# Attention and MLP block: transposes of the probabilities behind the keys' remainder, weighted sums two heads late and ahead of the scores, one round trip per head, early queries and keys in plain fp32

### What is the reference?

```python
q = jnp.einsum('bpd,hde->bphe', x, W_Q) + b_Q
k = jnp.einsum('bpd,hde->bphe', x, W_K) + b_K
v = jnp.einsum('bpd,hde->bphe', x, W_V) + b_V
scores = jnp.einsum('bqhe,bkhe->bhqk', q, k) / ATTN_SCALE
scores = jnp.where(causal, scores, IGNORE)
attn = jax.nn.softmax(scores, axis=-1)
z = jnp.einsum('bkhe,bhqk->bqhe', v, attn)
out = jnp.einsum('bqhe,hed->bqd', z, W_O) + b_O
...
x = x + _layernorm(_L0_attn_ref(_layernorm(x, axis=-1), ...), axis=-1)
x = x + _layernorm(_L0_ffn_ref(_layernorm(x, axis=-1), ...), axis=-1)
```

### What was edited?

- Step order on TensorE: queries and keys of head n+1, output projection of head n-3, weighted sum z of head n-2, scores of head n+1, and then, in every fourth step, the values. Each head's z and output projection come one step later than before. VectorE writes z's remainder behind the masking of the scores.
- VectorE transposes the probabilities of head n behind the remainders of both the queries and the keys of head n+1.
- Both sequences' transposed probabilities of a head make one round trip: one store and four loads, where there were two stores and eight loads of half the size. One activation and one subtraction split them, where there were two of each.
- Scores of each sequence's first 128 queries are one fp32 product of 128x128 from unsplit copies, which ScalarE writes from PSUM beside the split parts, instead of two fp32r products whose partial results VectorE added. VectorE's remainder of the queries covers only the late half, and one addition per sequence is gone from the masking.
- The reciprocals of a head's sums are one instruction behind z's remainder; the layer norms' parts sit behind the values or behind that reciprocal.
- The unpacking of the 4-bit weights moves from 6 pieces per chunk to 7 in each chunk but the first; its scaling moves from VectorE to GpSimd, its loads and stores from ScalarE's queue to SyncE's.
- In the change-over to the MLP two more gate and up products are started early, and the MLP's banks and intermediate tiles are assigned anew.

```diff
     last = STEPS_ALL - 1
     if n == last:
-        return [("gu", 0), ("T", n), ("pT", n - 1), ("out", n - 2), ("z", n - 1), ("gu", 1)]
+        return [("gu", 0), ("T", n), ("out", n - 3), ("z", n - 2), ("pT", n - 1), ("gu", 1)]
     if n == last + 1:
-        return [("out", n - 2), ("pT", n - 1), ("z", n - 1), ("gu", 2), ("out", n - 1)]
-    plan = [("q", n + 1), ("T", n), ("k", n + 1)]
+        return [("out", n - 3), ("z", n - 2), ("pT", n - 1), ("gu", 2), ("out", n - 2),
+                ("z", n - 1), ("gu", 3), ("out", n - 1)]
+    plan = [("q", n + 1), ("k", n + 1), ("T", n)]
+    if n % HEADS == HEADS - 2:
+        plan += [("xT", 0)]
+    if n > 2:
+        plan += [("out", n - 3)]
+    if n % HEADS == HEADS - 2:
+        plan += [("xT", 1)]
+    if n > 1:
+        plan += [("z", n - 2)]
     if n > 0:
         plan += [("pT", n - 1)]
-    if n % HEADS == HEADS - 2:
-        plan += [("xT", 0)]
-    if n > 1:
-        plan += [("out", n - 2)]
-    if n % HEADS == HEADS - 2:
-        plan += [("xT", 1)]
-    plan += [("scores", n + 1)]
-    if n > 0:
-        plan += [("z", n - 1)]
-    if n % HG == 0:
-        plan += [("v", t) for t in range(TT)]
-    return plan
+    values = [("v", t) for t in range(TT)] if n % HG == 1 else []
+
+    return plan + (values + [("scores", n + 1)] if n == 1 else [("scores", n + 1)] + values)
 
 
 STEPS = [(n, kind, m) for n in range(STEPS_ALL + 1) for kind, m in step_plan(n)]
+
+
+def vector_steps():
+
+    for n in range(STEPS_ALL + 1):
+        plan = step_plan(n)
+        if n > 1 and ("scores", n + 1) in plan:
+            plan.remove(("z", n - 2))
+            plan.insert(plan.index(("scores", n + 1)) + 1, ("z", n - 2))
+        yield from ((n, kind, m) for kind, m in plan)
...
-        self.q_both = [sb(f"qT{i}", [P, 2, CHUNK], F32R) for i in range(2)]
-        self.k_both = [sb(f"kT{i}", [P, 2, CHUNK], F32R) for i in range(2)]
-        self.qT = [[q[:, s, :] for s in range(2)] for q in self.q_both]
-        self.kT = [[k[:, s, :] for s in range(2)] for k in self.k_both]
+
+
+        self.qT = [[sb(f"qT{i}_{s}", [P, 2, P], F32R) for s in ("hi", "lo")] for i in range(2)]
+        self.kT = [[sb(f"kT{i}_{s}", [P, CHUNK], F32R) for s in ("hi", "lo")] for i in range(2)]
+        self.q_early = [sb(f"q_early{i}", [P, 2, P]) for i in range(2)]
+        self.k_early = [sb(f"k_early{i}", [P, 2, P]) for i in range(2)]
...
-        self.pT = [[sb(f"pT{b}_{s}", [P, SEQ], F32R) for s in ("hi", "lo")] for b in range(2)]
-
-
-        self.turned = [sb(f"turned{b}", [P, 4, 3, 32]) for b in range(2)]
-        self.back = [[sb(f"back{i}{b}", [P, 4, 3, 32]) for b in range(2)] for i in range(2)]
+
+
+
+        self.pT = [sb(f"pT_{s}", [P, 2, 2, P], F32R) for s in ("hi", "lo")]
+        self.turned = sb("turned", [P, 4, 3, 2, 32])
+        self.back = [sb(f"back{i}", [P, 4, 3, 2, 32]) for i in range(2)]
...
+        sp.wait_ge(s.turned, 2 * n + 2)
+        if n >= 2:
+            sp.wait_ge(s.back, 64 * (n - 1))
+        sp.dma_start(turned_v[i].rearrange("a i k c -> (a i) k c"),
+                     mem.turned[:].rearrange("p k u b j -> p k (u b j)")).then_inc(s.sent, 16)
         if n >= 2:
             sp.wait_ge(s.full, nth(("z", n - 2)))
-        for b in range(2):
-            sp.wait_ge(s.sent[b], 16 * (n + 1))
-            for k in range(4):
-                sp.dma_start(mem.back[i][b][32 * k:32 * k + 32].rearrange("p a u j -> p a (u j)"),
-                             turned_v[i][b][:, :, k].rearrange("a i c -> i a c")
-                             ).then_inc(s.back[b], 16)
+        sp.wait_ge(s.sent, 16 * (n + 1))
+        for k in range(4):
+            sp.dma_start(mem.back[i][32 * k:32 * k + 32].rearrange("p a u b j -> p a (u b j)"),
+                         turned_v[i][:, :, k].rearrange("a i c -> i a c")).then_inc(s.back, 16)
...
+    def queries(n, i, bank, bias):
+        by_half = bank.rearrange("p (b r e) -> p b r e", r=2, e=P)
+        full(n, mem.qT[i][0][:], by_half[:, :, 1, :], bias)
+        act.activation(mem.q_early[i][:], by_half[:, :, 0, :], ACT.Identity,
+                       bias=bias).then_inc(s.hi, 1)
...
+    def keys(n, i, bank, bias):
+        by_half = bank.rearrange("p (b r e) -> p b r e", r=2, e=P)
+        full(n, mem.kT[i][0][:], bank, bias)
+        act.activation(mem.k_early[i][:], by_half[:, :, 0, :], ACT.Identity,
+                       bias=bias).then_inc(s.hi, 1)
...
+                keys(count, h % 2, bank, mem.bias_k[:, h:h + 1])
+                for pair in pairs_of_step(n):
+                    weights_hi(pair)
+                done = piece_of_step(n - 1) if n else None
+                if done is not None:
+                    w4_hi(done)
...
-        bank, q, k, k_both = mem.ubank[u % UB], mem.qT[i], mem.kT[i], mem.k_both[i]
-        o = b * SEQ
-        nc.tensor.matmul(bank[:].rearrange("p (r e) -> p r e", e=P)[:, 0:4:3, :],
-                         q[0][:, o:o + P], k_both[:, :, o:o + P],
-                         start=True, stop=False, skip_group_check=True)
-        nc.tensor.matmul(bank[:, 0:P], q[1][:, o:o + P], k[0][:, o:o + P],
-                         start=False, stop=True, skip_group_check=True)
-        three(bank[:, P:384], [p[:, o + P:o + SEQ] for p in q],
...
+        bank, o = mem.ubank[u % UB], b * SEQ
+        nc.tensor.matmul(bank[:, 0:P], mem.q_early[i][:, b, :], mem.k_early[i][:, b, :],
+                         start=True, stop=True)
+        three(bank[:, P:384], [p[:, b, :] for p in mem.qT[i]],
+              [p[:, o:o + SEQ] for p in mem.kT[i]], True, True).then_inc(s.scores, 1)
...
-        chain.add(dve.tensor_tensor(pr[:, 0:P], bank[:, 384:512], mem.mask[:, P:SEQ], ALU.add))
-        for lo, hi, part, added in ((P, 384, 1, mem.mask[:]), (0, P, 0, pr[:, 0:P])):
-            if part == 0:
-                dve.wait_ge(s.dve, chain.value)
+        if u >= 2:
+            dve.wait_ge(s.turned, u - 1)
+        for lo, hi, part, mask in ((0, P, 0, mem.mask[:, P:SEQ]), (P, 384, 1, mem.mask[:])):
             last = dve.tensor_tensor_reduce(
...
+    def invert_sums(n, i):
+        dve.wait_ge(s.exp, 2 * n + 2)
+        dve.reciprocal(mem.rsum[i][:], mem.sums[i][:]).then_inc(s.rsum, 1)
...
+    X1_AT = {(5, "end"): (0, 1, 2), (9, "end"): (3, 4, 5, 6)}
+    NEXT_AT = {(10, "sum"): (0,), (12, "sum"): (1, 2), (13, "end"): (3, 4)}
...
+    def scaled(n):
+        pool.wait_ge(s.spread, n + 1)
+        if n:
+            pool.wait_ge(s.w4_stored, n * 32)
+        pair = mem.spread[:].bitcast(F16).rearrange("p (w r) -> p r w", r=2)
+        chain.add(pool.tensor_scalar(mem.scale[:], mem.scale[:], 16384.0, 1.0, ALU.mult, ALU.mult))
+        pool.wait_ge(s.pool, chain.value)
+        for r in range(2):
+            last = pool.tensor_tensor(mem.w4[:, r, :], pair[:, r, :], mem.scale[:], ALU.mult)
+        last.then_inc(s.w4, 1)
...
+            normalise(m, m % 2)
+            for pair in pairs_of_step(n):
+                weights_lo(pair)
+            piece = piece_of_step(n - 1) if n else None
+            if piece is not None:
+                scaled(piece)
```

More of the change, by code:

```diff
@@ L46, with piece_of_step @@
 FIRST_PAIRS = 4
+def piece_of_step(n):
+    c, j = n // HEADS, n % HEADS
+    if c and j in W4_SLOTS:
+        piece = (c - 1) * len(W4_SLOTS) + W4_SLOTS.index(j)
+        return piece if piece < PIECES else None
+    return None
 def pairs_of_step(n):
@@ L136, in full_places @@
             key = full_key(n, kind, m)
-            if key == LAST_Z:
+            if kind == "z" and n == STEPS_ALL:
                 at = place["z", m - 1] + FB
@@ L235, in __init__ @@
         self.act_v = [rows[:, i * CHUNK:(i + 1) * CHUNK] for i in range(2)]
-        self.iT = [*self.qT, *self.kT]
+        self.iT = [*([p[:] for p in k] for k in self.kT), *([p[:, i, :] for p in self.v]
+                                                            for i in range(2))]
         def bank(name, shape):
@@ L243, in __init__ @@
         self.obank = [bank(f"obank{i}", [P, 2, D]) for i in range(2)]
[L245 to L248, removed]
+        self.gbank = [*(self.fbank[GATES[i] % FB] for i in range(2)), self.fbank[bank_of(LAST_Z)]]
+        self.hbank = [self.ubank[(2 * STEPS_ALL - UB + i) % UB] for i in range(3)]
     def parts_of(self, pair):
@@ L292, in __init__ @@
         self.probs = sem("probs_ready")
-        self.turned = [sem(f"probs{b}_turned") for b in range(2)]
-        self.sent = [sem(f"turned{b}_stored") for b in range(2)]
-        self.back = [sem(f"turned{b}_back") for b in range(2)]
+        self.turned = sem("probs_turned")
+        self.sent = sem("turned_stored")
+        self.back = sem("turned_back")
         self.pT_hi = sem("pT_hi")
@@ L343, in mlp_plan @@
     if c == 0 and j < 2:
-        ahead = [("gu", 3)] if j == 0 else []
+        ahead = []
     if j == NT - 3:
@@ L353, with slot, before_in_slot, load_program @@
 MLP_STEPS = [(c, j, kind, m) for c in range(NCH) for j in range(NT) for kind, m in mlp_plan(c, j)]
-def slot(m):
```

(117 more changed lines are left out.)

162 lines of the change are left out of this document (66 added, 96 removed).

### Where does the old version spend its time?

How to read it: one execution, slowest core, us unless ns; L and a number is a source line. 1 busy time by engine, 2 the same in 40 slices (tenths; PEclk the granted TensorE clock), 3 DMA queues, 4 the chain that set the end, 5 groups by cost and what they waited for, 6 DMA issues and landing times.

```text
span 1744.5 us, 29181 instructions
## 1 busy us (share of the span) xinstructions
PE 1618.9 (93%) x9600; PEld 1408.5 (81%) x9600; DVE 1161.0 (67%) x3424; ACT 919.2 (53%) x2305; POOL 678.2 (39%) x1049
## 2 busy tenths in 40 slices
PE   5988999999999999999999999899999999999997
PEld 4777888887887888877888788777888888888886
DVE  3677776677677667777767767765565565655654
ACT  3666555555555555555555555553444444444443
POOL 3665333344344334434334433333333333333332
PEclk9999999999999999999999999999999999999999
DMA  3555344344334434434434434655000100100000
GB/s 109 155 168 146 106 116 134 94 119 136 98 111 140 118 94 136 124 99 112 135 96 119 136 107 142 178 155 188 24 25 13 37 25 13 35 27 13 25 21 17
DMA packets 244567, 167.80 MB, mean 96 GB/s; under 512 B 156224, under 2 KB 238272, under 8 KB 244416
## 3 DMA queue, kind: packets, MB, share of 16 engines
q1 hardware_dynamic: 217152, 147.04, 29.4%
q10 hardware_dynamic: 27264, 18.89, 3.5%
HBM read 94.53 MB, written 71.30 MB: 95 GB/s over the span
## 4 chain that ended last, share of the span: by engine, by line
PE 55%; DVE 25%; ACT 11%; issue 4%; DMA 2%; SPq 1%; POOL 0%; ACTq 0%; DVEq 0%; POOLq 0%
PE fbank L595 9%; PE fbank L597 9%; PE fbank L596 9%; DVE turned L935 6%; PE ubank L595 5%; PE ubank L597 4%; PE ubank L596 4%; DVE kT L771 4%; ACT probs L478 4%; PE obank L597 4%; PE obank L595 4%; PE obank L596 4%; ACT probs L476 3%; DVE probs L781 3%; DVE zT_lo L771 3%
## 5 line engine op out<-in xcount | busy, mean ns | idle before, releaser
L1085 POOL TENSOR_TENSOR pT_lo<-back,pT_hi 128x256 fp32r<-128x256 f32 x256 | 183.3, 732 | 384.3 <-ACT pT_hi L548 383.8
L1056 POOL TENSOR_SCALAR probs<-probs,rsum 128x128 f32<-128x128 f32 (+1 forms) x512 | 216.5, 437 | 272.2 <-DVE rsum L788 267.4
L595 PE MATMUL fbank<-xnT_hi,weights 128*128 128x512 f32 x768 | 313.5, 408 | 1.4 <-DVE xnT_lo L769 1.4
L597 PE MATMUL fbank<-xnT_hi,weights 128*128 128x512 f32 x768 | 303.8, 396 | 0.0
L596 PE MATMUL fbank<-xnT_lo,weights 128*128 128x512 f32 x768 | 303.8, 396 | 0.0
L476 ACT ACTIVATE probs<-probs,nmax 128x128 f32<-128x128 f32 x256 | 101.1, 395 | 256.0 <-DVE nmax L781 254.3
L597 PEld LDWEIGHTS fbank<-xnT_hi,weights 128*128 128x128 f32 x768 | 144.9, 189 | 35.6
L595 PEld LDWEIGHTS fbank<-xnT_hi,weights 128*128 128x128 f32 x768 | 145.2, 189 | 28.5 <-DVE xnT_lo L769 1.8
L596 PEld LDWEIGHTS fbank<-xnT_lo,weights 128*128 128x128 f32 x768 | 145.3, 189 | 26.5
L620 PE MATMUL ubank<-kT,qT 128*128 128x256 f32 x256 | 85.7, 335 | 87.0 <-DVE kT L771 87.0
L499 ACT ACTIVATE w_raw<-fbank 128x512 f32<-128x512 f32 x88 | 52.5, 597 | 191.9 <-PE fbank L597 191.9
(11 more groups left out here) (113 smaller groups left out, 4810.3 us busy)
## 6 DMA issues: line engine op xcount, KB each, us to landing
turned_scratch<-turned SPq DMA_DIRECT2D x256, 192.0 KB, 2.2
back<-turned_scratch SPq DMA_DIRECT2D x1024, 48.0 KB, 1.9
w_raw<-in_w_pairs SPq DMA_DIRECT2D x32, 256.0 KB, 2.9
w_hi_scratch<-w_hi ACTq DMA_DIRECT2D x48, 128.0 KB, 1.7
w_lo_scratch<-w ACTq DMA_DIRECT2D x48, 128.0 KB, 2.0
weights<-w_hi_scratch SPq DMA_DIRECT2D x8, 768.0 KB, 4.4
weights<-w_lo_scratch SPq DMA_DIRECT2D x8, 768.0 KB, 7.0
x_in<-in_x SPq DMA_DIRECT2D x8, 512.0 KB, 3.8
```

Source lines behind the costliest of these rows:

```text
L595: nc.tensor.matmul(out, a[0], b[0], start=start, stop=False, skip_group_check=skip)
L597: return nc.tensor.matmul(out, a[1], b[0], start=False, stop=stop, skip_group_check=skip)
L1056: last = pool.tensor_scalar(pr[:, lo:hi], pr[:, lo:hi], mem.rsum[i][b][:, part:part + 1], 1.0, ALU.mult, ALU.mult)
L1085: pool.tensor_tensor(lo[:].rearrange("p (u a j) -> p u a j", a=4, j=32), mem.back[m % 2][b][:, :, 0:2, :].rearrange("p a u j -> p u a j"), ...
```

### What were the times without the change?

| | |
|---|---|
| median of 3 runs | 1753.22 us (1748.05 to 1753.93) |
| profiled execution, its own time | 1746.33 us |
| its span in the trace | 1744.5 us |
| PE / PEld busy | 1618.9 us (93%) / 1408.5 us (81%) |
| DVE / ACT / POOL busy | 1161.0 (67%) / 919.2 (53%) / 678.2 us (39%) |
| granted TensorE clock, mean | 0.994 |
| DMA | 167.80 MB, 96 GB/s mean |
| chain that ended last | PE 55%, DVE 25%, ACT 11%, issue 4%, DMA 2% |

### Did it help?

Change in run time: -4.7%.

The changed kernel took 1668.41 us (median of 4 runs, 1665.76 to 1672.13) beside 1753.06 us for the kernel before: a ratio of 0.9526, 95% interval 0.9503 to 0.9549, 85 us less.

What follows compares the result with a forecast made beforehand. TensorE paces attention, stopping at the scores for the keys' remainder: 87.0 us plus 0.15 us for each of 120 stops, about 105 us. Less 6.6 us and some 10 to 15 us that stay: 1753 - 85 = 1668 us, range 1645 to 1705.

Steps and rivals of the forecast that it cites:

- The sum: Attention: of about 105 us lost at the scores, 6.6 us and some 10 to 15 us stay; 85 us go.
- The first long stop: TensorE's first wait at the scores, 6.6 us, was to stay because it belongs to the start.
- of the forecast kind: Steps where VectorE unpacks weights or normalises ahead of the queries' remainder: some 10 to 15 us of the loss come back.
- The cover: TensorE, before the scores: output product and z, 2.5 us of work, cover a keys' remainder that takes about 2 us.
- The way to the other side: ScalarE's longer chain sets the step: 0.1 us more over 128 steps, 13 us slower, 1766 us; chance of slower 0.04.
- The transposes' place: VectorE: the 1.03 us transpose moves behind the keys' remainder, which came 1.85 us after the keys' last product.
- No new wait of that size: Attention: no new wait as large as the scores' wait, since probabilities, round trip and z gain a step of slack.
- a step of slack: Attention: probabilities, their round trip and z each gain one step of slack; no time given.
- The early scores in fp32: TensorE's scores: one fp32 product replaces two fp32r ones of about the same sum, so its work hardly changes.

Runs made afterwards that it cites:

- both orders put back: Changed kernel with transposes again between the remainders of queries and keys, and scores again ahead of z on TensorE: 1909.90 us, ratio 1.0914.

### Why the time was forecast well, and where the reasons were incomplete

**The main cause.** The gain of 85 us (1753.06 to 1668.41 us) came from TensorE no longer stopping at the scores for the keys' remainder: 87.0 us in 120 stops before, 22.6 us in 20 after. What removed the stops is z, 1.1 us of TensorE's work (642.86 to 644.01 in the changed kernel's trace), standing between the keys' last product and the scores. With only the scores put ahead of z again, the changed kernel took 1745.88 us, and the wait was back at 94.1 us in 119 stops. But the order needs a partner: z's remainder has to be written before the reciprocals, which wait for ScalarE's exponentials. With only that place undone the changed kernel took 1741.72 us, with 72.5 us of waits for z's remainder at the output product. Neither of the two brings the gain without the other: TensorE's new order alone on the kernel before took 1776.22 us, 1.5% more than before. With z's remainder moved as well it took 1711.86 us, 40 us less than before; the rest of the gain needs the lighter rest of the change. The two heads of lateness matter too: with z ahead of the scores but still one head late, the kernel before took 1808.02 us, and TensorE waited 49.2 us for split probabilities and 63.8 us for z's remainder. With z two heads late (and the values a step later) it is the kernel of 1776.22 us, whose waits for z's remainder are 92.1 us and which shows none for split probabilities.

**The sum.** The prediction took 105 us as the loss (87.0 us shown and 0.15 us for each of 120 stops), left some 20 us of it and let 85 us go. What stayed at the scores is 22.6 us in 20 stops, some 26 us with the same 0.15 us each, so 79 us went by this estimate. The first long stop, put at 6.6 us, is 3.0 us now. Most of the rest are eight stops of 1.3 to 1.4 us each from 400 us on. The one that ends at 546.76 is of the forecast kind, with the norms' parts ahead of the queries' remainder. It starts with ScalarE, though, which waits 3.25 us for the probabilities' return, so that exponentials and reciprocal are late. TensorE's other waits, which the sum put at nothing, grew by 11 us. That the median time fell by just 85 us is in part luck: the spans of the profiled executions differ by 74.2 us only, of which these terms and 3 us behind attention make 71. The kernel before took 1746.33 us in its profiled execution, less than in any of its four runs, and the changed kernel 1672.13 us, its slowest.

**The cover.** The prediction set 2.5 us of TensorE's work (output product and z) against about 2 us from the keys' last product to their remainder. In the trace of the changed kernel these are 2.56 and 2.26 us (641.45 to 644.01 and to 643.71). This step was right, though the margin was 0.3 us and not 0.5. The way to the other side that the prediction named, ScalarE's longer chain, did not set the step: ScalarE has 6% of the chain that ended last, where it had 11%.

**The transposes' place: this step failed.** The prediction counted it as a help that VectorE's transpose of 1.03 us moves behind the keys' remainder. Put back between the remainders of queries and keys, it made the changed kernel faster, 1655.04 us. Once z covers the remainder there is little left to shorten, and later transposes send the probabilities later: ScalarE's wait for their return was 51.1 us in the changed kernel and 18.7 us with the transposes between, and TensorE's 10.1 us of waiting for the split probabilities disappeared. On the kernel before, the move alone lowered the wait at the scores from 87.0 to 26.5 us and gained 3 us (1748.29 against 1751.21 us), while TensorE's waits for the split probabilities rose from 5.0 to 32.9 us and those for z's remainder from 8.3 to 24.2 us. It was a large help only where nothing covers the remainder: with the scores ahead of z, the place made 164 us (1909.90 against 1745.88 us).

**"No new wait of that size": true, but not for the reason given.** The prediction said that z gained a step of slack. The prediction also gave the probabilities and their round trip a step of slack, yet ScalarE's waits for the return grew from 33.9 to 51.1 us. Being one head later does not loosen z's remainder, as the output product moved by one head with it. In fact it got tighter: z no longer stands between the scores and the next output product, so the exponentials, and whatever waits for them, come closer to that product. In a step without values TensorE took 5.25 us before from the first score product to the next output product:

```profile
637.27 0.38 PE L620 MATMUL ubank<-kT,qT 128*128 128x256 f32 x1 [0.46 <-DVE kT L771]
...
641.52 0.75 DVE L771 SCALAR_TENSOR_TENSOR zT_lo<-fbank,bias_v,zT_hi 128x512 fp32r<-128x512 f32 x1 [0.25 <-ACT zT_hi L471]
...
642.52 0.28 PE L595 MATMUL obank<-wo_hi,zT_hi 128*128 128x256 f32 x1
```

In such a step of the changed kernel it took 3.95 us, with z's remainder written early, at 639.42:

```profile
637.50 0.39 PE L663 MATMUL ubank<-k_early,q_early 128*128 128x128 f32 x2
...
639.42 0.74 DVE L813 SCALAR_TENSOR_TENSOR zT_lo<-fbank,bias_v,zT_hi 128x512 fp32r<-128x512 f32 x1
...
641.45 0.28 PE L639 MATMUL obank<-wo_hi,zT_hi 128*128 128x256 f32 x1
```

Before, z's remainder ended 5.0 us behind the first score product, which the new order would not leave time for. What kept it in time was its place ahead of the reciprocals, which the prediction did not name. The Trainium skill, PSUM — Partial Sum Buffer, section "Engine vs sequencer instructions", says that the queues of ScalarE, VectorE and GpSimdE are strictly first in, first out. The trace of the new order alone agrees: z's high part was written by 635.22, but z's remainder started only at 637.98, right behind a reciprocal that had waited 0.72 us for the exponentials.

**The lighter rest: not in the sum, but needed.** Two kernels with the same order on TensorE in attention, with z's remainder ahead of the reciprocals and the transposes between, differ in the round trip, the fp32 early scores, the weights' pieces, their scaling on GpSimd, their loads and stores on SyncE's queue, the norms' places and the change-over to the MLP: 1711.86 us without these and 1655.04 us with them. VectorE is busy 104 us less with them. The change-over and the MLP can hold no more than 2 us of the difference, as the kernels take 571.5 and 570.0 us behind the start of their last score product. Which of the others makes the 57 us was not tried apart.

**The early scores in fp32.** The prediction called them neutral for TensorE. The score products of one sequence take 0.58 us from first start to first start of the next (644.01 to 644.59), where they took 0.59 us before (637.97 to 638.56). The Trainium skill, FP8 and Floating Point Precision, section "TensorE Precision Notes", has true fp32 as four passes through the array. By that, one 128x128 fp32 product would cost as much as 512 columns in one pass, which is an estimate of 0.24 us, as 256 columns take 0.12 us here. The trace agrees: beside three products of 0.12 us each, 0.22 us of the block's 0.58 us are left for it. The two fp32r products that it replaced, of 256 and 128 columns, took 0.23 us of 0.59 us, more than the 0.18 us that their 384 columns would come to at that pace. So TensorE lost nothing.

### What carries over to other kernels?

When the busiest engine stops for a short evacuation in every step, put independent work of that engine between producer and consumer; then look for which result of the moved work has just become urgent, and see what stands ahead of it in the in-order queue that makes it. Here the new order on the busiest engine alone lost 24 us (1776.22 against 1751.79 us); with the result that had become urgent put ahead as well, it gained 40 us (1711.86 against 1751.75 us). A reordering that shortens an uncovered chain can cost time once the chain is covered, since it takes its time from another chain, so try each part of a combined change by itself.

### What did the runs show that I had not expected?

- The effects do not add: transposes behind the keys' remainder cost 13 us, saved 3 us or saved 164 us, depending on what stood around them.
- The clock fell with the longest stops. With both orders put back the mean granted clock was 0.960 against 0.987 in the changed kernel, and 0.960 is what 8% of the time at 1.2 GHz and the rest at 2.4 GHz would give; TensorE's listed waits were 224.5 against 60.1 us, and its busy time rose from 1599.6 to 1669.6 us for the same products. So only some 187 of the 242 us were waits at the scores. That the stops lowered the clock was not shown apart. The other kernels here, with fewer or shorter stops, stayed at 0.986 to 0.996.
- Fewer packets did not shorten the traffic by much: all packets went from 244,567 to 152,399, those under 512 B went from 156,224 to 14,912, and the load and store queues' share from 32.9% of 1744.5 us (574 us) to 31.0% of 1670.3 us (518 us).
